# Edge loads by sixteens, a bucket count shared with ScalarE, chunk buckets by one product, and earlier node loads

**Profile.** How to read it: one execution, slowest core, us unless ns; L and a number is a source line. 1 busy time by engine, 2 the same in 40 slices (tenths; PEclk the granted TensorE clock), 3 DMA queues, 4 the chain that set the end, 5 groups by cost and what they waited for, 6 DMA issues and landing times.

```text
span 3965.1 us, 55697 instructions
## 1 busy us (share of the span) xinstructions
PE 2902.4 (73%) x14757; PEld 2115.9 (53%) x14757; DVE 2177.5 (55%) x5453; ACT 1092.5 (28%) x2949; POOL 1384.8 (35%) x1395
## 2 busy tenths in 40 slices
PE   0195378888856976946929999999988937954584
PEld 0053345454536975835927544466757726943474
DVE  6999477777764434056784423244356473342544
ACT  0193123333313432024520143411014013421232
POOL 0477577777733422564000000001000175312162
PEclk9997689999976997975969999999999957976697
DMA  0250244444444754810018400077834826742176
GB/s 15 25 60 2 80 143 158 155 160 154 158 85 149 253 169 156 276 30 17 6 61 257 138 0 0 0 236 217 244 115 143 263 55 207 225 148 84 47 228 210
DMA packets 288295, 508.74 MB, mean 128 GB/s; under 512 B 64062, under 2 KB 161382, under 8 KB 287686
## 3 DMA queue, kind: packets, MB, share of 16 engines
q1 hardware_dynamic: 236374, 402.08, 33.2%
q0 software_dynamic: 51696, 103.76, 8.9%
HBM read 404.19 MB, written 101.51 MB: 128 GB/s over the span
## 4 chain that ended last, share of the span: by engine, by line
PE 70%; DVE 14%; issue 5%; DMA 4%; POOL 2%; ACT 2%; POOLq 1%; SPq 1%; DVEq 1%; ACTq 1%
PE psum L1017 19%; PE psum L1317 12%; PE psum L836 7%; PE psum L2582 6%; PE psum L845 6%; PE psum L2593 6%; PE psum L636 4%; PE psum L2139 4%; PE psum L1307 3%; DVE arena L517 1%; DVE big_b L422 1%; PE psum L1105 1%; POOLq L216 1%; POOL rows_by_slot L2378 1%; PE psum L2569 1%
## 5 line engine op out<-in xcount | busy, mean ns | idle before, releaser
L1017 PE MATMUL psum<-big_a_rounded,arena_rounded 128*128 128x512 f32 (+1 forms) x3125 | 765.0, 401 | 95.5 <-DMA arena_rounded<-adjacency 95.5
L1017 PEld LDWEIGHTS psum<-big_a_rounded,arena_rounded 128*128 128x128 f32 (+1 forms) x3125 | 576.5, 188 | 243.8 <-issue 100.5
L795 POOL DMA_INDIRECT big_b<-table,edge_row x440 | 453.0, 1030 | 182.8 <-PE psum L845 100.4
L1317 PE MATMUL psum<-w_area,arena 128*128 128x256 f32 (+2 forms) x1400 | 429.7, 444 | 18.9 <-ACT arena L1383 8.6
L836 PE MATMUL psum<-big_b 128*128 128x512 f16 x1320 | 371.5, 392 | 29.2 <-DVE big_b L812 28.1
L810 DVE TENSOR_SCALAR big_b<-big_b,last_in_chunk 128x1600 f16<-128x1600 f16 x440 | 300.0, 682 | 158.8 <-PE psum L845 125.3
L1055 POOL TENSOR_TENSOR big_b<-big_b,w_area 128x256 f32<-128x256 f32 (+1 forms) x75 | 56.8, 792 | 870.9 <-ACT w_area L1046 870.9
L1317 PEld LDWEIGHTS psum<-w_area,arena 128*128 128x128 f32 x1400 | 285.9, 237 | 137.8 <-issue 97.9
L845 PE MATMUL psum<-big_b 128*128 128x256 f32 x880 | 313.8, 440 | 0.0
L2582 PE MATMUL psum<-arena,big_b 128*128 128x128 f32 x2240 | 287.7, 281 | 21.5 <-issue 10.9
L2582 PEld LDWEIGHTS psum<-arena,big_b 128*128 128x128 f32 x2240 | 271.5, 197 | 27.5 <-issue 15.2
(11 more groups left out here) (432 smaller groups left out, 4518.3 us busy)
## 6 DMA issues: line engine op xcount, KB each, us to landing
arena_rounded<-adjacency SPq DMA_DIRECT2D x250, 384.0 KB, 3.8
big_b<-in_L_ffn_W_dram SPq DMA_DIRECT2D x112, 512.0 KB, 4.1
arena_rounded<-adjacency SPq DMA_DIRECT2D x125, 448.0 KB, 4.3
arena_rounded<-adjacency SPq DMA_DIRECT2D x125, 352.0 KB, 3.6
arena<-rows_by_slot SPq DMA_DIRECT2D x168, 129.0 KB, 2.4
adjacency<-big_b SPq DMA_DIRECT2D x25, 800.0 KB
adjacency<-big_b SPq DMA_DIRECT2D x25, 768.0 KB, 3.9
big_a<-outputs_by_token SPq DMA_DIRECT2D x24, 640.0 KB, 6.6
```

The lines of the kernel that those rows point to most:

```text
L795: pool.indirect_dma_start(self.rows[:, k % STEP, :], None, c.table, bass.IndirectOffsetOnAxis(ap=c.edge_row[:, k:k + 1], axis=0)).then_inc ...
L1017: ins = pe.matmul(out, left, self.parts[:, s, :], start=s == 0, stop=last, skip_group_check=True)
L1317: ins = pe.matmul(bank[:, 0:hi - lo], self.columns[:, u % 2, b * P:(b + 1) * P], self.w[:, b, lo:hi], start=b == 0, stop=b == self.blocks - 1)
```

**Old kernel.**

| what | us |
|---|---|
| median of 3 runs | 3959.42 (3957.86 to 3959.75) |
| the profiled execution's own time | 3966.89 |
| its span | 3965.1 |
| TensorE busy | 2902.4 (73%) |
| VectorE busy | 2177.5 (55%) |
| ScalarE busy | 1092.5 (28%) |
| GpSimd busy | 1384.8 (35%) |
| DMA in the slices from about 10 to 30 us | 23 to 26 GB/s, where the edge arrays are loaded |
| DMA in the slices from about 31 to 33 us | 375 and 432 GB/s, where the slots are filled |

**Reference program.**

```python
def _L0_gnn_ref(x, W, edge_vals, edge_row, edge_col):
    h = x @ W.T
    msgs = edge_vals[:, None] * h[edge_col]
    return jax.ops.segment_sum(msgs, edge_row, num_segments=N_NODES)
# x: (3125, 256) f32; W: (256, 256) f32
# src, dst: (50000,) int32, in 0..3124; edge_weight: (50000,) f32
...
# later: L0_ffn, L1_gnn, L1_ffn, L2_gnn, L2_ffn, L3_gnn, L3_ffn on the same nodes and edges
```

**Patch.** Each edge array is loaded by three transfers instead of two: rows 0 to 111, rows 112 to 126, and the short last row. ScalarE counts the masks of the first 30 buckets, by a copy with a sum each, and starts after every fifth mask; VectorE's reduction counts the last 20. The chunk buckets come from one comparison with the 50 bucket begins, one to a partition, and a product with ones on TensorE, less one, instead of 49 dependent steps on VectorE. The stage that turns the first weights goes to the background, and it and the load of the node table now stand right behind the chunk buckets, ahead of the clearing of the slots.

```diff
+EVEN_ROWS = FULL_ROWS // 16 * 16
@@ SortPlan
+        self.by_scalar, self.mask_step = 30, 5
+        junk = c.w_area[:, 0:self.by_scalar * (PER_ROW + 1) // 2].bitcast(F16)
@@ SortPlan.sync
-            sp.dma_start(to[0:FULL_ROWS, :], src[0:FULL_ROWS * PER_ROW].rearrange("(p j) -> p j", j=PER_ROW)
-                         ).then_inc(c.loads.sem, 16)
+            for lo, hi in ((0, EVEN_ROWS), (EVEN_ROWS, FULL_ROWS)):
+                sp.dma_start(to[lo:hi, :], src[lo * PER_ROW:hi * PER_ROW].rearrange("(p j) -> p j", j=PER_ROW)
+                             ).then_inc(c.loads.sem, 16)
             sp.dma_start(to[FULL_ROWS:FULL_ROWS + 1, 0:REST],
@@ SortPlan
+    def scalar(self, act):
+        for b in range(self.by_scalar):
+            if b % self.mask_step == 0:
+                act.wait_ge(self.masked.sem, self.y0 + b // self.mask_step + 1)
+            ins = act.activation(self.junk[:, b, 0:PER_ROW], self.masks[:, b, :], ACT.Copy, accum_out=self.total[:, b:b + 1])
+        ins.then_inc(self.counted.sem, 1)
@@ SortPlan.vector
         for b in range(BUCKETS):
-            v.mark(dve.tensor_scalar(self.masks[:, b, :], self.bucket16, float(b), None, ALU.is_equal))
-        v.wait(dve)
-        dve.tensor_reduce(self.total, self.masks, AX_X, ALU.add).then_inc(self.counted.sem, 1)
+            ins = dve.tensor_scalar(self.masks[:, b, :], self.bucket16, float(b), None, ALU.is_equal)
+            if b >= self.by_scalar:
+                v.mark(ins)
+            elif b % self.mask_step == self.mask_step - 1:
+                ins.then_inc(self.masked.sem, 1)
+        v.wait(dve)
+        dve.wait_ge(self.masked.sem, self.y0 + self.by_scalar // self.mask_step)
+        dve.tensor_reduce(self.total[:, self.by_scalar:BUCKETS], self.masks[:, self.by_scalar:BUCKETS, :], AX_X,
+                          ALU.add).then_inc(self.counted.sem, 1)
@@ ChunkBuckets
+    def tensor(self, pe):
+        c = self.c
+        pe.wait_ge(self.compared.sem, self.k0 + 1)
+        pe.matmul(c.bank[2][:, 0:CHUNKS], c.ones[0:BUCKETS, :], self.begun, start=True, stop=True
+                  ).then_inc(self.summed.sem, 1)
@@ ChunkBuckets.vector
-        v.mark(dve.memset(plan.bucket_all, 0.0))
-        v.wait(dve)
-        for b in range(1, BUCKETS):
-            v.mark(dve.scalar_tensor_tensor(out=plan.bucket_all, in0=c.iota[:, 0:CHUNKS],
-                                            scalar=plan.ends[:, b:b + 1], in1=plan.bucket_all,
-                                            op0=ALU.is_ge, op1=ALU.add))
-            v.wait(dve)
+        v.mark(dve.tensor_tensor(self.diagonal, c.ident[0:BUCKETS, 0:BUCKETS], plan.ends[0:BUCKETS, :], ALU.mult))
+        v.wait(dve)
+        v.mark(dve.tensor_reduce(self.first, self.diagonal, AX_X, ALU.add))
+        v.wait(dve)
+        dve.tensor_scalar(self.begun, c.iota[0:BUCKETS, 0:CHUNKS], self.first, None, ALU.is_ge
+                          ).then_inc(self.compared.sem, 1)
+        dve.wait_ge(self.summed.sem, self.m0 + 1)
+        v.mark(dve.tensor_scalar(plan.bucket_all, c.bank[2][:, 0:CHUNKS], -1.0, None, ALU.add))
+        v.wait(dve)
@@ network
     do(ChunkBuckets(c, by_src, build.s0, build.e0))
+    whole = (TILES - 1) * P
+    w0 = do(TurnWeights(c, T["L0_gnn_W"], D, D, background=True))
+    nodes = do(Load(c, [(c.x[:, 0:TILES - 1, :], T["x"][0:whole, :].rearrange("(t p) d -> p t d", p=P)),
+                        (c.x[0:LAST, TILES - 1, :], T["x"][whole:NODES, :])]))
     cleared = do(ClearSlots(c))
     sort = do(SortColumns(c, by_src, c.big_a[:, 2000:10000]))
-    do(Degrees(c, by_src, c.arena[:, 2000:5500]))
-    whole = (TILES - 1) * P
-    nodes = do(Load(c, [(c.x[:, 0:TILES - 1, :], T["x"][0:whole, :].rearrange("(t p) d -> p t d", p=P)),
-                        (c.x[0:LAST, TILES - 1, :], T["x"][whole:NODES, :])]))
-
-
-    w0 = do(TurnWeights(c, T["L0_gnn_W"], D, D))
-    project_nodes(w0.out, nodes)
+    do(Degrees(c, by_src, c.arena[:, 2000:5500]), w0)
+
+
+    project_nodes(w0.out, nodes, w0)
```

More of the change, by code:

```diff
@@ L330, in __init__ @@
         self.f0 = self.filled.reserve(1)
-        self.l = c.loads.reserve(16 * 6)
+        self.l = c.loads.reserve(16 * 9)
         self.counted = c.counter("bucket_counts_ready")
-        self.k0 = self.counted.reserve(1)
+        self.k0 = self.counted.reserve(2)
+        self.by_scalar, self.mask_step = 30, 5
+        junk = c.w_area[:, 0:self.by_scalar * (PER_ROW + 1) // 2].bitcast(F16)
+        self.junk = junk.rearrange("p (b j) -> p b j", b=self.by_scalar)
+        self.masked = c.counter("bucket_masks_made")
+        self.y0 = self.masked.reserve(self.by_scalar // self.mask_step)
         self.summed = c.counter("bucket_sums_ready")
@@ L350, in sync @@
         sp.dma_start(self.slots, self.fill).then_inc(self.slot_filled.sem, 16)
-        sp.wait_ge(c.loads.sem, self.l + 16 * 6)
+        sp.wait_ge(c.loads.sem, self.l + 16 * 9)
         sp.wait_ge(self.slot_filled.sem, self.g0 + 16)
@@ L358, in tensor @@
         c = self.c
-        pe.wait_ge(self.counted.sem, self.k0 + 1)
+        pe.wait_ge(self.counted.sem, self.k0 + 2)
         pe.matmul(c.bank[0][:, 0:BUCKETS], c.earlier[:, :], self.total, start=True, stop=True)
@@ L384, in vector @@
                                         in1=self.position, op0=ALU.add, op1=ALU.mult))
-        dve.wait_ge(c.loads.sem, self.l + 16 * 6)
+        dve.wait_ge(c.loads.sem, self.l + 16 * 9)
         v.mark(dve.tensor_scalar(self.high_i, self.key_i, 7, None, ALU.arith_shift_right))
@@ L452, in __init__ @@
         self.s0, self.e0 = first_summed, first_evicted
+        self.begun = c.arena[0:BUCKETS, 0:CHUNKS]
+        self.diagonal = c.arena[0:BUCKETS, CHUNKS:CHUNKS + BUCKETS]
+        self.first = c.arena[0:BUCKETS, CHUNKS + BUCKETS:CHUNKS + BUCKETS + 1]
+        self.compared = c.counter("bucket_counts_ready")
+        self.k0 = self.compared.reserve(1)
+        self.summed = c.counter("bucket_sums_ready")
+        self.m0 = self.summed.reserve(1)
+    def tensor(self, pe):
[3 more added lines that the diff above has]
+                  ).then_inc(self.summed.sem, 1)
     def vector(self, dve):
         c, v, plan = self.c, self.c.v, self.plan
-        v.mark(dve.memset(plan.bucket_all, 0.0))
+        v.mark(dve.tensor_tensor(self.diagonal, c.ident[0:BUCKETS, 0:BUCKETS], plan.ends[0:BUCKETS, :], ALU.mult))
         v.wait(dve)
-        for b in range(1, BUCKETS):
-            v.mark(dve.scalar_tensor_tensor(out=plan.bucket_all, in0=c.iota[:, 0:CHUNKS],
-                                            scalar=plan.ends[:, b:b + 1], in1=plan.bucket_all,
-                                            op0=ALU.is_ge, op1=ALU.add))
-            v.wait(dve)
+        v.mark(dve.tensor_reduce(self.first, self.diagonal, AX_X, ALU.add))
[5 more added lines that the diff above has]
+        v.wait(dve)
         v.mark(dve.tensor_scalar(c.chunk_need[:, :], plan.bucket_all[0:1, :], float(self.e0 + 1), None, ALU.add))
@@ L1476, with __init__ @@
 class TurnWeights(Stage):
-    def __init__(self, c, W, rows, K, vectors=()):
+    def __init__(self, c, W, rows, K, vectors=(), background=False):
+        self.background = background
         self.c, self.W, self.parts, self.blocks, self.rows = c, W, rows // P, K // P, rows
```

**Estimate beforehand.** The later of VectorE chain and scatter bounds the read back. Scatter gains 28 us from its start and about 4 in length; read back near 441 instead of 496.3, 55 at best, 53 weighed: 3906 us, range 3896 to 3918.

**After the run.** The edit saved 1.4% of the run time.

The changed kernel took 3904.31 us (median of 4 runs, 3903.04 to 3907.86) against 3959.59 us for the kernel before (4 runs beside them, 3957.86 to 3961.16). The ratio is 0.9862, 95% interval 0.9845 to 0.9879: 55.3 us, or 1.4%, faster. The profiled execution has a span of 3901.3 us and took 3903.04 us.

A forecast was written before the change was run, and what follows sets the result against it.

The forecast's parts named there:

- The limit that changes hands: Ahead of the read back: VectorE chain 78 us shorter, ending at 418; scatter, ending at 441, becomes the limit.
- The edge loads: In front of the plan's end: edge arrays spread over the engines arrive at about 15 instead of 34.8, 19 us less.
- The shared count: In front of the plan's end: ScalarE counts 30 buckets beside the masks, ending 7 to 11 us earlier, 9 taken.
- The plan's end: End of the sort plan, where the scatter starts: both about 28 us earlier, from edge loads and count.
- The shorter scatter: GpSimd's 230 issues: about 4 us less, a smaller part at the 1.43 us pitch beside busy VectorE, more at 1.27.
- The later stages: Everything behind the read back: all stays as it is, no change in time.
- The feared way to a slower kernel: Adjacency build: longer TensorE idling lowers the granted clock by 0.06, costing 60 us; about 3975 with a slower count; slower 0.02.

**Why the prediction was right, and which terms of it were too small.**

The time forecast was 3906 us, range 3896 to 3918; measured were 3904.31 us. The path was forecast as it came. That the number is within 2 us of it is in part luck: the read back gained 60.1 us where the forecast had 55 at best and, with no term that says why, took 53 into the sum, and of the 60.1 the medians of these runs show 55.3.

The main cause of the outcome: the read back of the sorted edges, from which all the rest of the program follows, is issued at 436.23 us instead of 496.30. It waits for the later of two chains, GpSimd's scatter of 230 columns and the stages beside it (called the VectorE chain here, with their work on TensorE and ScalarE, up to the last load that they issue). Before, the VectorE chain ended last by some 22 us; now the scatter does: SyncE's queue waited 23.4 us for GpSimd ahead of the read back. What starts the scatter sooner counts in full, and what shortens only the VectorE chain counts until the scatter is the limit.

- **The limit that changes hands.** The forecast had the VectorE chain shortened by 78 us, to 418 us, and the scatter ending at 441 us as the new limit, so that the read back would gain 55 us. The trace shows the last foreground load at 410.66 us, which by the 2.25 us between that load and the read back in the kernel before puts the chain's end at 412.9, and the read back 4.17 us behind the last scatter issue at 432.06. With the node table and the first weights loaded late again, the VectorE chain grew by 17.9 us and the kernel took 3904.42 us, no change. With the old chunk buckets alone it took 3911.68 us, 7.4 more, though that stage alone is 31.8 us longer. With both set back it took 3927.52 us, 23.2 more. Gains that add up would have given 18, 32 and 50. These three kernels ran in another set of runs than the 3904.31, and the kernel before took 5.4 us more there; their read backs, 0.9, 9.0 and 25.3 us later than the changed kernel's, say the same without that doubt.
- **The edge loads.** The forecast was 19 us, on the reading that one DMA engine carries all 127 full rows. Measured were 21.7: VectorE waits 3.39 us instead of 25.11. Put back alone, the two-transfer load moved the scatter's start by 21.8 us and the read back by 21.3, and the kernel took 3921.68 us. The term was 2.7 us too small: the nine transfers were landed at 13.05 us and not at 15, and 34.8 less 15 is 19.8 and not 19. The forecast's comparison, that the fill of the slots right behind the loads moved at around 400 GB/s, is misplaced but helps the reading. In the trace of the kernel before, the fill moved at up to 448 GB/s between some 27.5 and 30 us (not at 31 to 33, as the table of the time before has it), while the last edge load was still under way; before and behind the fill the rate was 25 GB/s until the arrays were there at 34.78. The Trainium skill, page *DMA: Bandwidth & Descriptors*, section *Why a DMA increments its semaphore by 16 and not by 1*, states that a transfer uses the largest number of engines up to 16 that divides the slowest dimension of both its sides, and that 127 partitions go to one engine. By that rule 112 rows use 16 and 15 rows use 15. The traces agree: from 14 to 24 us the old loads took 6.6% of the time of 16 engines, about one engine's share, at 25 GB/s, and the new ones took 74% of it from 9 to 11 us, ahead of the fill, with all nine issued and landed between 7.96 and 13.05 us.
- **The shared count.** The forecast was 9 us, from 0.55 to 0.7 us for a ScalarE copy with its sum. It took 0.51 us from one to the next, the 0.19 us read of the sum lying beside the next copy, so the gain was 11.4 us. That is net of a table load of 1.28 us ahead of ScalarE's first count, which the sum did not have. With the count on VectorE alone the read back was 10.6 us later and the kernel 10.1 us slower than the changed one beside it.
- **The plan's end**, by the scatter's first issue, came 33.1 us earlier (111.32 against 144.45), not 28: the two small errors above point the same way. This is the mis-sized term, and it is why the read back gained 60.1 us where 55 were forecast.
- **The shorter scatter.** The forecast was about 4 us less, because a smaller part of it runs at a pitch (the time from one issue to the next) of 1.43 us, seen beside busy VectorE stages. The size came, but a busy VectorE is not the condition: from 120 to 270 us of the changed kernel, while the columns are sorted, VectorE was busy for 148.1 of 150 us and the pitch was 1.27. The pitch was 1.42 only beside the degrees and the old chunk buckets. From first to last issue it took 320.7 us where it had taken 325.1; with the old chunk buckets alone it took 325.3 again. So the stage that went cost the scatter 4.4 to 4.6 us as well.
- **The later stages.** The forecast was that they stay. The rest of the span was 3468.8 us before and 3465.1 and 3459.3 in two profiles after. The feared way to a slower kernel, a lower granted clock in the adjacency build, did not come, though TensorE did stand idle longer before the build, 51.26 us against 28.09. In the first 20 us behind the read back the granted clock was 0.51 before and 0.58 after, in the next 20 us 0.91 in both; from about the read back to the build's end the granted clock was 0.93 before (500 to 1180 us) and 0.94 after (440 to 1115 us).

**What to carry to other kernels.**

Where a stage waits for two chains, write down when each would end alone. A saving ahead of their fork counts in full, and one on the longer chain counts only up to the gap; here two steps that shorten one chain by some 49 us were worth 25.3 at the read back. Do not put a price on such a step by itself: the earlier node loads were worth 16.3 us as the first step and 0.9 as the second. The slack left on the shorter chain, 23 us here (412.9 against 436.23), is what a next change could use by moving work off the scatter, which was not tried. And look at the rate of every load at the head of a program: here transfers of 127 rows moved at 25 GB/s, and cutting them into 112 and 15 rows brought the data 21.7 us sooner.

**What the runs showed of the hardware that was not expected.**

GpSimd's indirect DMA issues ran at two speeds in these traces, and which one goes with what VectorE did beside them. Timeline of the changed kernel, GpSimd: first while VectorE compares one tile in SBUF with a value for each partition (sorting the columns), then while it compares two tiles in SBUF without a pause (degrees), and last with VectorE idle.

```profile
201.43 0.96 POOL L739 DMA_INDIRECT edge_slots<-arena  x1 [0.30 <-issue]
202.69 0.96 POOL L739 DMA_INDIRECT edge_slots<-arena  x1 [0.30 <-issue]
...
312.81 1.12 POOL L739 DMA_INDIRECT edge_slots<-arena  x1 [0.30 <-issue]
314.23 1.11 POOL L739 DMA_INDIRECT edge_slots<-arena  x1 [0.30 <-issue]
...
404.50 0.97 POOL L739 DMA_INDIRECT edge_slots<-arena  x1 [0.31 <-issue]
405.77 0.97 POOL L739 DMA_INDIRECT edge_slots<-arena  x1 [0.30 <-issue]
```

The pitch is 1.26 us in the first pair, 1.42 in the second and 1.27 in the third. So the slow pitch is not that of any busy VectorE: it was busy for 148.1 of the 150 us from 120 to 270 us, and for all of 281 to 349 us. In the kernel before the pitch changed from one to the other at 417 us, where the degrees ended. The old chunk buckets, also with two inputs in SBUF, had the slow pitch too, and they are what made the scatter 4.4 us longer. The Trainium skill, page *SBUF — State Buffer*, section *Who interferes with whom*, states that a VectorE instruction with two SBUF inputs contends with a GpSimd instruction that reads SBUF. The pitches beside one input and beside two fit that, but the two stages differ in more than the inputs, and no run here took the second input away, so the cause is not shown.

ScalarE's read of its accumulator is an instruction of its own, 0.19 us long. It started 0.44 us after its copy did, and the next copy started 0.09 us after it, 0.53 us after the first; from then on a copy started every 0.51 us. No run here has the same copy without its sum, so what the sum costs is not shown.
